# Layer 1 of a tower on rounded operands in three single passes, with one set of windows and other pairs of slabs for the last product

### Which function is being tuned?

```python
e = jnp.stack([tbl_f[ids[:, f]] for f in range(32)], axis=1)      # (1024, 32, 32): row, field, dim
for W in (filter_0, filter_1):          # (1, 32*32, 128) and (1, 32*128, 128)
    z = jnp.einsum('bhd,bmd->bhmd', x0, prev)       # x0 = e; prev = e in layer 1
    z = z.reshape(b, h * m, d)
    cur = jax.nn.relu(jnp.einsum('bpd,pn->bnd', z, W[0]))
    prev = cur
    outs.append(cur)
z = jnp.sum(jnp.concatenate(outs, axis=1), axis=-1)               # (1024, 256)
h = jnp.concatenate([z, dense_ctx], axis=1)
h = jnp.maximum(h @ W_top1 + b_top1, 0.0)                         # 512
h = jnp.maximum(h @ W_top2 + b_top2, 0.0)                         # 256
y = h @ W_top3
```

### What was edited?

The four chunks of layer 1 of slabs 1 to 7 are computed from a rounded and a low part of the pair products and of the folded filter, in three single passes. ScalarE rounds each chunk (round_pairs), VectorE subtracts (split_pairs). The base and the windows have one buffer in place of two, so the reads of a slab wait for all pair products of the slab before. The last product of slab 1 is for itself alone, those of slabs 2, 4 and 6 also for slabs 3, 5 and 7; its rows stand as (block, field, slab). The leads change, and so do the order of the opening on VectorE, the points of GpSimd's first gathers and the number of warm-up transposes.

```diff
--- before.py
+++ after.py
@@ -101,21 +101,21 @@
 
 LEAD = {
     "x0": [29],
-    "pairs": [50, 46, 42, 38, 34], "last high": [31], "last low": [29],
+    "pairs": [50, 46, 42, 38, 34], "high": [45, 43, 40, 36], "lows": [43, 41, 38, 34], "last high": [31], "last low": [29],
     "layer 1": [26, 23, 20, 17, 15], "finish": [12], "low": [11], "sum": [-7],
 }
 
 NO_TURN = {"multiply": [], "copy": [], "transpose": []}
 EARLY_LEAD = {
-    1: LEAD | NO_TURN | {"x0": [22], "pairs": [18, 16, 14, 12, 10], "last high": [9], "last low": [8],
-                         "layer 1": [14, 12, 10, 8, 6], "finish": [4], "low": [3], "sum": [-17]},
-    2: LEAD | NO_TURN | {"pairs": [36, 34, 32, 30, 28]},
+    1: LEAD | NO_TURN | {"x0": [22], "pairs": [18, 16, 14, 12, 10], "high": [17, 15, 13, 11], "lows": [15, 13, 11, 9],
+                         "last high": [8], "last low": [7], "layer 1": [13, 11, 9, 7, 5], "finish": [4], "low": [3], "sum": [-17]},
+    2: LEAD | NO_TURN | {"pairs": [38, 36, 34, 32, 29], "high": [36, 34, 32, 30], "lows": [34, 32, 30, 28], "last high": [27], "last low": [25], "layer 1": [26, 23, 20, 18, 15]},
 }
 LATER_LEAD = LEAD | NO_TURN
 FIRST_SUM_AT = 9
 SUM2_AT, FIRST_SUM2_AT = 26, 10
 ADD_AT, ADD_LAG = 3, 3
-WARM_UP = 40
+WARM_UP = 48
 MLP_AFTER = 5
 HALVES = 2
 HALF_COLS = COLS // HALVES
@@ -126,7 +126,7 @@
 GROUPS = HALVES + SLABS - 1
 VECTOR_COPIES = [1, 3]
 W1_HIGH = [2, 4, 6]
-W1_LOW = [2, 2, 5]
+W1_LOW = [2, 4]
 W0_LAST_AT = 1
 W0_HIGH_AT, W0_LOW_AT = 4, 7
 MLP_EARLY = [2, 1, 1]
@@ -150,7 +150,7 @@
             other = (m + s + SHIFTS * t) % FIELDS
             used = np.full(P, True)
         else:
-            block, which, m = np.unravel_index(np.arange(P), (P // FIELDS, TWO, LAST_FIELDS))
+            block, m, which = np.unravel_index(np.arange(P), (P // FIELDS, LAST_FIELDS, TWO))
             other = m + LAST_FIELDS
             used = (block < BLOCKS) & (which == t - FULL)
         a[used, t] = (other * FIELDS + m)[used]
@@ -213,7 +213,7 @@
 
 def has_last(n):
 
-    return n >= EARLY and (n - EARLY) % TWO == 0
+    return n == EARLY or n > EARLY and n % TWO == 0
 
 
 def chunks(n):
@@ -264,8 +264,10 @@
         x0_twice = sb("x0_twice", [P, EARLY, TILES, 2 * FIELDS])
         turning = sb("turning", [P, TILES, PAIR_COLS])
         ident = sb("ident", [P, P])
-        base = sb("base", [P, 2, COLS])
-        window = sb("window", [P, 2, FULL, COLS])
+        base = sb("base", [P, COLS])
+        window = sb("window", [P, FULL, COLS])
+        pairs_hi = sb("pairs_hi", [P, FULL, COLS], F32R)
+        pairs_lo = sb("pairs_lo", [P, FULL, COLS], F32R)
         base_last = sb("base_last", [BLOCK_K, 2, COLS])
         window_last = sb("window_last", [BLOCK_K, 2, COLS])
         pairs = sb("pairs", [P, 2, CHUNKS, COLS])
@@ -277,6 +279,8 @@
         w0 = sb("w0", [P, FOLDS, UNITS])
         w0_tail = sb("w0_tail", [LAST_FIELDS, UNITS])
         w0_last = sb("w0_last", [BLOCK_K, TWO, UNITS], F32R)
+        w0_hi = sb("w0_hi", [P, FULL, UNITS], F32R)
+        w0_lo = sb("w0_lo", [P, FULL, UNITS], F32R)
         cur1 = sb("cur1", [P, COLS])
         cur1_hi = sb("cur1_hi", [P, 2, COLS], F32R)
         cur1_lo = sb("cur1_lo", [P, 2, COLS], F32R)
@@ -340,6 +344,8 @@
         copied_scalar = sem("copied_scalar")
         copied_vector = sem("copied_vector")
         pairs_ready = sem("pairs_ready")
+        pairs_high = sem("pairs_high")
+        pairs_low = sem("pairs_low")
         last_high = sem("last_high")
         last_low = sem("last_low")
         layer1_done = sem("layer1_done")
@@ -448,22 +454,22 @@
             def read_windows(n):
 
                 sp.wait_ge(scratch_written[n], 16 * 2)
-                wait(sp, pairs_ready, pairs_before(n - 1))
-                sp.dma_start(base[:, n % 2, :],
+                wait(sp, pairs_ready, pairs_before(n))
+                sp.dma_start(base[:],
                              fields(n, 0, [row, FIELDS], [0, SHIFTS])).then_inc(window_loaded[n], 16)
                 for t in range(FULL):
-                    sp.dma_start(window[:, n % 2, t, :],
+                    sp.dma_start(window[:, t, :],
                                  fields(n, SHIFTS * t, [row, FIELDS], [row, SHIFTS])).then_inc(window_loaded[n], 16)
 
             def read_last(n):
 
-                two = [0 if n + 1 == SLABS else slab, TWO]
-                if n + 1 < SLABS:
+                two = [0 if n == EARLY else slab, TWO]
+                if n > EARLY:
                     sp.wait_ge(scratch_written[n + 1], 16 * 2)
                 for to, first in ((base_last, 0), (window_last, LAST_FIELDS)):
                     for block in range(BLOCKS):
                         sp.dma_start(to[block * FIELDS:(block + 1) * FIELDS, n // TWO % 2, :],
-                                     fields(n, first, two, [row, LAST_FIELDS])).then_inc(last_loaded[n], 16)
+                                     fields(n, first, [row, LAST_FIELDS], two)).then_inc(last_loaded[n], 16)
 
             sp.dma_start(ids_sb[:], ids_t).then_inc(ids_loaded, 16)
             sp.wait_ge(ids_loaded, 16)
@@ -577,13 +583,11 @@
             for g in range(SLAB_GATHERS):
                 gather(g)
             pool.wait_ge(multiplied, CHUNKS)
-            gather(SLAB_GATHERS)
-            pool.wait_ge(copied_vector, len(VECTOR_COPIES))
-            gather(SLAB_GATHERS + 1)
+            for i in range(2):
+                gather(SLAB_GATHERS + i)
             pool.wait_ge(multiplied, HALVES * CHUNKS)
-            gather(SLAB_GATHERS + 2)
-            pool.wait_ge(transposed, HALVES * CHUNKS)
-            gather(SLAB_GATHERS + 3)
+            for i in range(2, SLAB_GATHERS):
+                gather(SLAB_GATHERS + i)
             for i, step in enumerate(GATHER_AT):
                 pool.wait_ge(mix_done, step + 1)
                 gather(2 * SLAB_GATHERS + i)
@@ -604,7 +608,8 @@
 
             def round_w0():
                 act.wait_ge(w0_ready, 3)
-                nc.scalar.activation(w0_last[:], w0[0:BLOCK_K, FULL:, :], ACT.Copy).then_inc(w0_high, 1)
+                nc.scalar.activation(w0_last[:], w0[0:BLOCK_K, FULL:, :], ACT.Copy)
+                nc.scalar.activation(w0_hi[:], w0[:, 0:FULL, :], ACT.Copy).then_inc(w0_high, 1)
 
             def multiply(n, s):
 
@@ -624,6 +629,12 @@
                                               mix[(n * STEPS + s) % MIX_BANKS][:, cols],
                                               ACT.Copy, scale=scale_of(n, j, h))
                 op.then_inc(prods_done, 1)
+
+            def round_pairs(n, t):
+                act.wait_ge(pairs_ready, pairs_before(n) + t + 1)
+                if t == 0:
+                    wait(act, layer1_done, cur1_before(n) if n > EARLY else 0)
+                nc.scalar.activation(pairs_hi[:, t, :], pairs[:, n % 2, t, :], ACT.Copy).then_inc(pairs_high, 1)
 
             def round_last(n):
                 act.wait_ge(pairs_ready, pairs_before(n) + CHUNKS)
@@ -673,6 +684,8 @@
                         round_w0()
                     for later, t in due(n * STEPS + s, "copy"):
                         copy_pairs(later, 0, t)
+                    for later, t in due(n * STEPS + s, "high"):
+                        round_pairs(later, t)
                     for later, _ in due(n * STEPS + s, "last high"):
                         round_last(later)
                     for later, _ in due(n * STEPS + s, "finish"):
@@ -702,6 +715,7 @@
 
             def low_w0():
                 dve.wait_ge(w0_high, 1)
+                nc.vector.tensor_tensor(w0_lo[:], w0[:, 0:FULL, :], w0_hi[:].bitcast(F32), ALU.subtract)
                 low = slice(2 * FIELDS, 3 * FIELDS)
                 nc.vector.tensor_tensor(w0_last[low, :, :], w0[low, FULL:, :], w0_last[low, :, :].bitcast(F32),
                                         ALU.subtract).then_inc(w0_low, 1)
@@ -745,14 +759,21 @@
                     dve.wait_ge(window_loaded[n], 16 * (FULL + 1))
                     wait(dve, layer1_done, cur1_before(n - 1))
                 if i < FULL:
-                    nc.vector.tensor_tensor(by_tile(pairs[:, n % 2, i, :]), by_row(window[:, n % 2, i, :]),
-                                            by_row(base[:, n % 2, :]), ALU.mult).then_inc(pairs_ready, 1)
+                    nc.vector.tensor_tensor(by_tile(pairs[:, n % 2, i, :]), by_row(window[:, i, :]),
+                                            by_row(base[:]), ALU.mult).then_inc(pairs_ready, 1)
                 else:
                     dve.wait_ge(last_loaded[n], 16 * 2 * BLOCKS)
                     two = n // TWO % 2
                     wait(dve, last_low, lasts_before(n))
                     nc.vector.tensor_tensor(by_tile(pairs[0:BLOCK_K, n % 2, LAST, :]), by_row(window_last[:, two, :]),
                                             by_row(base_last[:, two, :]), ALU.mult).then_inc(pairs_ready, 1)
+
+            def split_pairs(n, t):
+                dve.wait_ge(pairs_high, (n - EARLY) * FULL + t + 1)
+                if t == 0:
```

(49 more changed lines are left out.)

### What did one profiled run look like?

The page is one execution under the profiler, slowest core; times in us unless marked ns, Lnnn a source line. Parts: engine busy times, 40 slices in busy tenths (PEclk is TensorE's granted clock), DMA queues, the critical chain, the costliest instruction groups (busy, mean ns, idle before and its releaser), DMA issues.

```text
span 262.8 us, 3834 instructions; the slowest of 8 cores (259.6 to 262.8 us)
## 1 busy us (share of the span) xinstructions
PE 235.4 (90%) x991; PEld 180.4 (69%) x991; DVE 189.6 (72%) x591; ACT 173.9 (66%) x603; POOL 164.9 (63%) x177
## 2 busy tenths in 40 slices
PE   7499959269999799989999859989998999999996
PEld 7377836157778577867778537867786768888875
DVE  0568966067858996698669398798669965778951
ACT  1258815049579865995689266986599668988622
POOL 5255627065885689959884657665755775669760
PEclk9979979858999999999999999999999999999999
DMA  4571656657455955684657955784444444444300
GB/s 117 134 213 30 181 131 131 201 113 212 79 104 116 271 113 97 148 215 80 110 99 189 275 118 97 164 230 107 97 80 80 84 80 80 81 82 90 70 0 3
DMA packets 14608, 32.19 MB, mean 123 GB/s; under 512 B 2121, under 2 KB 4458, under 8 KB 14586
## 3 DMA queue, kind: packets, MB, share of 16 engines
q0 software_dynamic: 5344, 16.26, 33.8%
q1 hardware_dynamic: 9242, 15.69, 19.4%
HBM read 15.29 MB, written 0.92 MB: 62 GB/s over the span
## 4 chain that ended last, share of the span: by engine, by line
PE 41%; DMA 21%; DVE 14%; issue 8%; POOL 7%; ACT 4%; SPq 4%; POOLq 1%; DVEq 0%
DVE prod L799 10%; PE mix L965 10%; PE mix L967 9%; PE mix L966 9%; DMA window_last<-fields_scratch 9%; PE layer_ps L944 6%; DMA fields_scratch<-land 5%; ACT prod L623 4%; SPq L465 3%; DMA land<-in_table,idx 2%; DMA tails<-in_tails 2%; DMA prod<-prod 2%; POOL part L550 2%; POOL land L500 1%; PE mix L916 1%
## 5 line engine op out<-in xcount | busy, mean ns | idle before, releaser
L623 ACT ACTIVATE prod<-mix,x 128x128 f32<-128x128 f32 x492 | 136.4, 385 | 34.8 <-PE mix L967 33.3
L799 DVE SCALAR_TENSOR_TENSOR prod<-mix,x,prod 128x128 f32<-128x128 f32 x404 | 111.1, 342 | 32.0 <-ACT prod L623 15.9
L965 PE MATMUL mix<-w_hi,cur_hi 128*128 128x512 f32 x256 | 114.6, 448 | 9.2 <-DVE prod L799 8.8
L966 PE MATMUL mix<-w_lo,cur_hi 128*128 128x512 f32 x256 | 101.4, 396 | 0.0
L967 PE MATMUL mix<-w_hi,cur_lo 128*128 128x512 f32 x256 | 101.2, 395 | 0.0
L965 PEld LDWEIGHTS mix<-w_hi,cur_hi 128*128 128x128 f32 x256 | 49.1, 192 | 28.9 <-DVE prod L799 13.0
L541 POOL DMA_DIRECT2D prod<-prod x30 | 27.7, 924 | 55.6 <-DVE prod L799 42.4
L966 PEld LDWEIGHTS mix<-w_lo,cur_hi 128*128 128x128 f32 x256 | 49.0, 191 | 15.9 <-issue 7.0
L967 PEld LDWEIGHTS mix<-w_hi,cur_lo 128*128 128x128 f32 x256 | 48.7, 190 | 10.8
L550 POOL TENSOR_TENSOR part<-prod 128x512 f32<-128x512 f32 x30 | 47.0, 1568 | 6.5 <-DMA prod<-prod 6.5
L500 POOL DMA_INDIRECT land<-in_table,idx x32 | 34.3, 1072 | 16.4 <-DVE turning L737 6.1
(11 more groups left out here) (72 smaller groups left out, 118.8 us busy)
## 6 DMA issues: line engine op xcount, KB each, us to landing
prod<-prod POOLq DMA_DIRECT2D x30, 512.0 KB, 5.1
window<-fields_scratch SPq DMA_DIRECT2D x28, 256.0 KB, 5.0
prod<-in_w SPq DMA_DIRECT2D x4, 512.0 KB, 4.9
base<-fields_scratch SPq DMA_DIRECT2D x7, 256.0 KB, 4.1
top<-in_top SPq DMA_DIRECT2D x2, 512.0 KB, 10.1
fields_scratch<-land SPq DMA_DIRECT2D x14, 64.0 KB
base_last<-fields_scratch SPq DMA_DIRECT2D x12, 64.0 KB
window_last<-fields_scratch SPq DMA_DIRECT2D x12, 64.0 KB
```

Source lines behind the costliest of these rows:

```text
L623: op = nc.scalar.activation(prod[:, tile % PROD_TILES, i, cols], mix[(n * STEPS + s) % MIX_BANKS][:, cols], ACT.Copy, scale=scale_of(n, j, h))
L799: nc.vector.scalar_tensor_tensor(so_far, mix[(n * STEPS + s) % MIX_BANKS][:, cols], scale_of(n, j, h), so_far, ALU.mult, ALU.add).then_inc ...
L965: nc.tensor.matmul(bank[:], hi, w1_hi[:, cols], start=True, stop=False)
L966: nc.tensor.matmul(bank[:], hi, w1_lo[:, cols], start=False, stop=False)
```

### What were the times without the change?

| | before |
|---|---|
| median of 3 runs | 264.11 us (263.96 to 264.35) |
| the profiled execution's own time, its span on the slowest core | 265.13 us, 262.8 us |
| PE busy | 235.4 us (90%), 991 matmuls |
| DVE busy | 189.6 us (72%) |
| ACT busy | 173.9 us (66%) |
| POOL busy | 164.9 us (63%) |
| L944 PE, layer 1 in full float32, 28 products in 56 records | 29.6 us busy |
| L748 DVE, pair products 128x512, x28 | 29.9 us busy, mean 1,070 ns |
| L774 DVE, low part of layer 1's result 128x512, x7 | 4.8 us busy, mean 684 ns |
| L649 ACT, rounding 128x512, x7 | 4.3 us busy, mean 617 ns |
| VectorE idle before the sum of the folds (L836), for a transfer | 9.2 us |

### Faster or slower?

Run time went up by 4.0%.

The changed kernel takes 274.86 us (median of 4 runs, 273.88 to 275.88), against 264.23 us of the kernel before in the same session: a ratio of 1.0395, 95% interval 1.0343 to 1.0447. It is 10.6 us slower, outside the range of the prediction and on the other side.

The account below looks back on a forecast made before the run. The prediction took TensorE, as far as it is kept fed, to bound the kernel from step 0 to the tail. 264.1 - 1 - 7.5 - 3 + 6 - 1.5 = 257.1, plus 1.5 for stalls: 258.6 us, between 251 and 267.

Parts of the forecast that it names:

- What three passes save on TensorE: Layer 1 products on TensorE: three single passes cost 0.69 us against 0.87 in float32, 5 us off over 28 products.
- What the added work on VectorE costs: Four subtractions more a slab: 4.3 us of 27, VectorE at about 99%, leaving 1 us of TensorE's 5 us gain.
- uneven stalls of a full VectorE: Allowance of 1.5 us added to the summed 257.1 us for a VectorE with no room left.
- The other side of the forecast: VectorE the bound, slabs 1 to 6 each 1 us longer, slab 2's reads stalled: 268 us; chance of slower 0.26.
- The waits that the rest of the change moves: TensorE's waits and the opening, apart from the three passes: terms of -7.5, -3, +6 and -1.5 us.
- -7.5 (slab 1's last product): TensorE's 7.5 us wait, held by a transfer needing slab 2's rows, goes as slab 1 doubles its own rows.
- -3 (the same wait in slab 5): 3.3 of the 8.8 us at L965 are this wait; the later pairs get the same slack, 3 us off.
- +6 (one set of windows, slab 2's reads): Slab 2's reads start only behind slab 1's products, its last product waits for slab 3's rows: 6 us more.
- -1.5 (the opening): The opening turns its rows without waiting for the folds, for which VectorE idled 9.2 us: 1.5 us off.
- most of it is lost again: Claim that VectorE, at about 99% with the subtractions, takes back most of the 5 us saved on TensorE.

### Why the kernel became slower, and where the prediction failed

**The main cause.** At the start of each of slabs 2 to 6, VectorE works off a pair product and the new subtraction one behind the other while GpSimd adds, and both are drawn out from 0.7 to 1.8 us. For 3.4 us it starts nothing that frees a PSUM bank; TensorE uses up its six banks, idles 2.7 to 2.8 us, and then in 27 of 40 places (five slabs on eight cores) runs about 8 passes, 3.4 us, at a granted clock of 1.2 GHz. Moving one subtraction in four by one step, behind the next multiply-add, took the kernel from 274.86 to 261.38 us, and cutting only GpSimd's additions around that place to 16 of their 512 columns took it to 257.28 us with VectorE's order untouched. The 13.5 us of the one step can be added up: five waits shorter by 1.7 us (2.8 against 1.1) are 8.5 us, and 3.4 falls of the clock a core at 1.6 us (8 starts at 0.43 us in place of 0.23) are 5.4 us, in sum 13.9. That the clock has a price of its own is shown by the run in which TensorE did useless passes in the wait: 270.24 us, with VectorE as late as before. The Trainium skill says in "TensorE: Matmul & The Clock Gate", section "What's actually happening", that a clock gate halves TensorE's clock from 2.4 to 1.2 GHz by how busy it has been. These starts agree.

**What three passes save on TensorE: right.** The prediction took 5 us off, from the distances of starts. With only the subtractions taken out (the third pass takes the rounded products again), the kernel was 4.2 us faster (252.23 us) than with layer 1 back in float32 (256.43 us), and that with all the roundings on ScalarE.

**What the added work on VectorE costs: the step that failed.** The prediction multiplied 4 operations a slab by their mean of 1.07 us, put VectorE at about 99% of a slab, and let this only eat up TensorE's gain, so that the split was still worth 1 us; 1.5 us more stood for uneven stalls of a full VectorE. It started from a stretch with 85%, while slabs 1 to 6 of the kernel before have 77 to 84%. In fact VectorE was busy 77% of the span, 75 to 90% in slabs 1 to 6, and the split cost 18.4 us (274.86 against 256.43 us with layer 1 alone in float32). The mean hid what mattered: 22 of the 28 subtractions took about 0.7 us, and the six beside GpSimd's additions 1.7 to 1.75 us, five of them at the one place in a slab where the pair product already was drawn out. There the kernel before waited 0.8 to 1.4 us per slab; 1.75 us more of work that frees no bank fell almost whole on TensorE. The share of an engine over a slab says nothing on such a place: with the same work and one number changed the kernel was 13.5 us faster. The Trainium skill, "GPSIMD Engine Reference", section "1. Specifications", has the ground for it: GpSimd's SBUF interfaces are shared with VectorE, with contention for VectorE instructions that have two SBUF inputs. The traces agree: products and subtractions read two SBUF tensors and are drawn out to 1.8 us; multiply-adds with an operand in PSUM keep their 1.11 us for four beside the same additions.

**The other side of the forecast** was named (VectorE the bound, slabs 1 to 6 longer by 1 us, a stall of slab 2's reads, 268 us), but by load and too small: slabs 2 and 3 grew by 2.4 to 2.7 us, by a stall and a low clock, and in slab 1 TensorE waited 2.8 us for banks in all, and never for slab 2's pairs.

**The waits that the rest of the change moves: right in direction, with two terms off that partly cancel.** The prediction summed -7.5 (slab 1's last product), -3 (the same wait in slab 5), +6 (one set of windows, slab 2's reads) and -1.5 (the opening), so -6. With layer 1 in float32 and all the rest changed, the kernel took 256.43 us, 7.8 us less than before. By stages, as medians of the eight cores of the two traces: layer 2 began at 18.4 us in place of 20.1, so -1.7 for the opening. Slab 0, in which slab 1's last product is awaited, took 35.5 us in place of 41.2, so -5.7 and not -7.5: on the slowest cores the wait went from 7.5 to 2.9 us, but a new one of 3.7 stood for the low part of slab 1's result, 0.4 before. Slab 4, with the wait for slab 5's last product, took 27.1 in place of 29.7, so -2.6 (3.3 of wait on one core before, none on another). What the single set of windows costs would show in slab 1, in which slab 2's reads and last product are awaited. It took 26.5 us on the four cores whose clock stayed, against 26.3 before, and 27.8 to 28.1 on the other four, where the clock fell behind the wait at the slab's start: so +0.2 for the windows, some 1.5 more for the clock in half of the cores, not +6. That the sum came as near as it did is in part luck.

**A second loss, in no term of the prediction,** is in the preparation of slab 1. Its subtractions stand two steps ahead of the passes that need them. TensorE waits for each: 9.3 us over four chunks, 6.1 of them for the first, whose pass came at 38.4 us, against 34.2 on the same core with layer 1 in float32. The timeline of the changed kernel shows the two engines in step with each other, TensorE waiting for VectorE's subtraction and VectorE, ahead of the next one, for TensorE's pass:

```profile
44.36 0.39 PE L996 MATMUL mix<-w_hi,cur_lo 128*128 128x512 f32 x1
44.79 1.13 DVE L820 SCALAR_TENSOR_TENSOR prod<-mix,x_twice,prod 128x128 f32<-128x128 f32 x4 [1.16 <-PE mix L996]
45.83 0.68 DVE L775 TENSOR_TENSOR pairs_lo<-pairs,pairs_hi 128x512 fp32r<-128x512 f32 x1
46.57 0.50 PE L971 MATMUL layer_ps<-pairs_hi,w_hi 128*128 128x512 f32 x1 [1.14 <-DVE pairs_lo L775]
```

Slab 1's layer 2 begins at 59.0 us in the changed kernel (median of its eight cores), at 54.5 with layer 1 in float32 and at 53.6 with the subtractions left out. So the subtractions bring about 5 us here, and it is the run without them that shows it. With the one subtraction moved, which touches slabs 3 to 7 alone, the kernel still is 5.0 us slower than with layer 1 in float32 (261.38 against 256.43 us). Its slab 1 begins at 58.3 us, 3.8 later than there, which is most of the difference. From there to the last step the two take the same, 184.2 and 184.4 us, and without the subtractions it is 181.2: so of some 3 us that three passes gain in this part, the subtractions, though well placed, still cost nearly all. Here the prediction's "most of it is lost again" is borne out. Later subtractions or other leads for slab 1 were not tried, so what of the 5 us their places cost, and what their work, is open.

### What carries over to other kernels?

Price work added to an engine that is half idle at the place where it will stand in that engine's order: add up what stands there between two instructions that release the neighbour, with the durations that the rows show at this place and not their mean, and set it against the buffers' slack. In this kernel, operations of VectorE on two SBUF tensors should not stand next to each other where GpSimd adds. An operation that frees a buffer between them was worth more than moving them far away without a look at what stands there: 261.4 us for one step, 265.0 us with all four 9 or 10 steps later, where several met GpSimd's additions again and took 2.0 to 2.5 us. When a wait grows a little and the time much, look at the granted clock behind it.

### What was not expected of the hardware?

At step 1 of slabs 2 to 6 of the changed kernel, waits of TensorE of 2.7 to 2.8 us were followed by about 8 passes at 1.2 GHz in 27 of 40 places, and by full speed in 13. At the same places of all the kernels traced, no wait of up to 1.4 us was followed by the low clock. But one of 3.28 us in the kernel before was followed by full speed, and one of 1.85 us in the kernel without subtractions by the low clock. So the length of the wait alone does not tell whether the clock falls. In the places shown, VectorE's operations on two SBUF tensors ended about 0.55 us behind GpSimd's addition, as if they did most of their work only when it was over (a reading of the rows, not tested by itself), and took 2.5 times their 0.7 us and more; its multiply-adds were left alone.
